# A recommendation tower on one core: row numbers made one chunk ahead, and seven of ten gathers placed one by one among GpSimd's arithmetic

### What does this kernel compute?

```python
# B = 512 rows of the batch, F = 39 embedding tables, D = 16
e = stack([tbl_f[ids[:, f]] for f in range(39)], axis=1)      # [512, 39, 16]
h = x = e
for W, b in ((W0, b0), (W1, b1), (W2, b2)):                   # 128 outputs each
    z = einsum('bfd,bgd->bfgd', x, h)
    cur = relu(einsum('bfgd,fgl->bld', z, W) + b)
    h, direct = cur[:, :64], cur[:, 64:]                      # last layer: direct = cur
    outs.append(direct)
z = concatenate(outs, axis=1).sum(-1)
h = maximum(concatenate([z, dense_ctx], axis=1) @ W_top1 + b_top1, 0)
h = maximum(h @ W_top2 + b_top2, 0)
y = h @ W_top3
```

### What does the change do?

GpSimd adds `ids` and `bases` into `rows_sb` one chunk ahead of the gathers that read it (the first three chunks have a tile of their own, `rows_first`). In the loop, gathers 0 to 2 stay at the start of a chunk, gathers 3 and 4 follow layer 1's low part, and gathers 5 to 9 stand one by one behind the products and low parts that follow. SyncE's list is not touched.

```diff
+            def make_rows(i, q):
+                if not known(i, 1):
+                    pool.wait_ge(gathered[q], i * (NG * 16))
+                pool.tensor_tensor(rows_sb[:, q, :], ids_sb[:, bass.ds((i * 2 + q) * NG, NG)],
+                                   bases_sb[:], ALU.add).then_inc(rows_ready, 1)
+
             def begin_gather(i, q):
                 if not known(i, 0):
                     pool.wait_ge(xT_written[q], i * (3 * 16))
-                pool.tensor_tensor(rows_sb[:, q, :], ids_sb[:, bass.ds((i * 2 + q) * NG, NG)],
-                                   bases_sb[:], ALU.add).then_inc(rows_ready, 1)
-                pool.wait_ge(rows_ready, i * 2 + (q + 1))
                 pool.sem_inc(gathers_begun, 1)
+                pool.wait_ge(rows_ready, 1 if known(i * 2 + q, 0, 1, 2) else i * 2 + (q - 1))
+                pool.sem_inc(gathers_begun, 1)
...
             pool.wait_ge(ids_in, 32)
+            pool.tensor_tensor(rows_first[:], ids_sb[:, 0:3 * NG].rearrange("p (c g) -> p c g", g=NG),
+                               bases_sb[:].unsqueeze(1).to_broadcast([P, 3, NG]), ALU.add).then_inc(rows_ready, 1)
             for c in range(3):
                 begin_gather(c // 2, c % 2)
-                gather(c % 2, range(NG))
+                gather(c % 2, range(NG), rows_first[:, c, :])
+            make_rows(1, 1)
...
                         begin_gather(1, 1)
                         gather(1, range(NG))
+                        make_rows(2, 0)
...
                     if gathers:
                         begin_gather(i + 1 + q, 1 - q)
-                        gather(1 - q, range(0, 3))
+                    gather_next(0, 3)
                     if not known(c, 1):
                         rest_b(1, c, 1)
-                    if gathers:
-                        gather(1 - q, range(3, NG))
+                    gather_next(3, 5)
                     if known(c, 1):
...
                     else:
                         if not last:
                             product(c + 2, 1)
+                            gather_next(5, 6)
                             rest0(pool, c + 2, 0)
+                            gather_next(6, 7)
                         rest_b(2, c, 1)
                         if not last:
+                            gather_next(7, 8)
                             product(c + 2, 2)
+                            gather_next(8, 9)
                             rest0(pool, c + 2, 1)
+                            gather_next(9, NG)
                         rest_b(2, c, 3)
+                    if gathers and not known(c, CHUNKS - 4):
+                        make_rows(i + 2, q)
                     if not last:
                         product(c + 2, 3)
```

More of the change, by code:

```diff
@@ L87, in build @@
         rows_sb = sb("rows_sb", [P, 2, NG], I32)
+        rows_first = sb("rows_first", [P, 3, NG], I32)
         emb = sb("emb", [P, 2, NG, D])
@@ L402, in begin_gather, with gather @@
                     pool.wait_ge(xT_written[q], i * (3 * 16))
-                pool.tensor_tensor(rows_sb[:, q, :], ids_sb[:, bass.ds((i * 2 + q) * NG, NG)],
-                                   bases_sb[:], ALU.add).then_inc(rows_ready, 1)
-                pool.wait_ge(rows_ready, i * 2 + (q + 1))
                 pool.sem_inc(gathers_begun, 1)
-            def gather(q, gathers):
+                pool.wait_ge(rows_ready, 1 if known(i * 2 + q, 0, 1, 2) else i * 2 + (q - 1))
+                pool.sem_inc(gathers_begun, 1)
+            def gather(q, gathers, rows=None):
+                rows = rows_sb[:, q, :] if rows is None else rows
                 for g in gathers:
@@ L413, in gather @@
                         out=emb[0:n, q, g, :], out_offset=None, in_=table,
-                        in_offset=bass.IndirectOffsetOnAxis(ap=rows_sb[0:n, q, g:g + 1], axis=0),
+                        in_offset=bass.IndirectOffsetOnAxis(ap=rows[0:n, g:g + 1], axis=0),
                     ).then_inc(gathered[q], 16)
@@ L465, in pair, with gather_next @@
                         continue
+                    def gather_next(n0, n1):
+                        if gathers:
+                            gather(1 - q, range(n0, n1))
                     if gathers:
                         begin_gather(i + 1 + q, 1 - q)
-                        gather(1 - q, range(0, 3))
+                    gather_next(0, 3)
                     if not known(c, 1):
                         rest_b(1, c, 1)
-                    if gathers:
-                        gather(1 - q, range(3, NG))
+                    gather_next(3, 5)
                     if known(c, 1):
                         product(3, 1)
+                        gather_next(5, 6)
                         rest_b(2, 1, 1)
+                        gather_next(6, 7)
                         rest0(pool, 3, 0)
+                        gather_next(7, 8)
                         product(3, 2)
+                        gather_next(8, 9)
                         rest_b(2, 1, 3)
+                        gather_next(9, NG)
                         rest0(pool, 3, 1)
```

### What does the profiler show before the change?

One profiled execution on the slowest core, in us unless ns is written; L12 is line 12 of the kernel. 1 busy time (PEld: TensorE's weight loads), 2 busy tenths in 40 slices (PEclk: granted clock), 3 DMA queues, 4 the chain that ended last, 5 costly groups with the idle time before them and its releaser, 6 DMA issues.

```text
span 645.8 us, 7691 instructions
## 1 busy us (share of the span) xinstructions
PE 602.6 (93%) x1949; PEld 368.9 (57%) x1949; DVE 543.7 (84%) x495; ACT 300.2 (46%) x347; POOL 494.4 (77%) x331
## 2 busy tenths in 40 slices
PE   0665999999999999999999999999999999999998
PEld 0222655556565666666566656566666666665553
DVE  0443987997989899998999899989999899989882
ACT  0312454544545463635455454536364554544433
POOL 6765798998989897989889898989898974902120
PEclk9985999999999999999999999999999999999999
DMA  7679598896977869696969889796969596947500
GB/s 229 153 183 259 171 258 228 193 243 151 241 209 207 248 162 259 149 249 156 261 143 247 203 206 245 169 255 156 258 150 251 155 251 177 214 112 178 147 1 0
DMA packets 101717, 124.75 MB, mean 193 GB/s; under 512 B 41531, under 2 KB 44475, under 8 KB 101446
## 3 DMA queue, kind: packets, MB, share of 16 engines
q1 hardware_dynamic: 96582, 123.29, 73.0%
q0 software_dynamic: 5120, 1.29, 1.8%
HBM read 121.55 MB, written 2.98 MB: 193 GB/s over the span
## 4 chain that ended last, share of the span: by engine, by line
PE 75%; POOL 14%; issue 4%; DMA 2%; SPq 2%; DVE 1%; ACT 1%; POOLq 0%; ACTq 0%
PE acc L709 35%; PE acc L685 28%; PE acc L670 10%; POOL emb L412 7%; POOL hl L257 3%; POOL z L249 3%; POOL hlb L430 2%; DMA xrep<-xT 1%; PE zs L781 1%; SPq L320 1%; DMA emb<-table,rows_sb 1%; SPq L342 1%; PE zs L729 1%; DVE zs L507 1%; DVE zf L507 1%
## 5 line engine op out<-in xcount | busy, mean ns | idle before, releaser
L685 PE MATMUL acc<-hl,w_sb 128*128 128x512 f32 x640 | 237.7, 493 | 1.7 <-ACT hl L829 1.7
L507 DVE TENSOR_TENSOR zf<-xrep,h 128x1024 f32<-128x1024 f32 x160 | 194.2, 1214 | 48.1 <-ACT h L799 30.7
L412 POOL DMA_INDIRECT emb<-table,rows_sb x160 | 165.3, 1033 | 55.4 <-issue 41.4
L829 ACT CAST hl<-zs 128x1024 fp32r<-128x1024 f32 x112 | 113.6, 1014 | 175.8 <-DVE zs L507 134.8
L685 PEld LDWEIGHTS acc<-hl,w_sb 128*128 128x128 f32 x640 | 121.3, 190 | 95.4 <-issue 63.7
L709 PE MATMUL acc<-zf,w1f_sb 128*128 128x512 f32 x320 | 155.7, 610 | 13.8 <-DVE zf L507 13.8
L430 POOL TENSOR_TENSOR hlb<-zb,hlb 128x1024 fp32r<-128x1024 f32 x48 | 114.1, 2377 | 53.6 <-ACT hlb L822 53.4
L709 PE MATMUL acc<-zf,w2f_sb 128*128 128x512 f32 x320 | 151.0, 594 | 1.7 <-DVE zf L507 1.5
L535 DVE TENSOR_TENSOR hl<-zs,hl 128x1024 fp32r<-128x1024 f32 x112 | 136.6, 1220 | 8.5 <-ACT hl L829 8.2
L507 DVE TENSOR_TENSOR zs<-xrep,h 128x1024 f32<-128x1024 f32 x112 | 136.9, 1222 | 0.0
L257 POOL TENSOR_TENSOR hl<-z,hl 117x1024 fp32r<-117x1024 f32 (+1 forms) x57 | 120.6, 2119 | 3.0 <-ACT hl L811 2.8
(11 more groups left out here) (41 smaller groups left out, 147.2 us busy)
## 6 DMA issues: line engine op xcount, KB each, us to landing
xrep<-xT SPq DMA_DIRECT2D x304, 256.0 KB, 5.2
xb<-xT SPq DMA_DIRECT2D x112, 234.0 KB
xrep<-xT SPq DMA_DIRECT2D x32, 128.0 KB
xa<-xT SPq DMA_DIRECT2D x16, 234.0 KB
emb<-table,rows_sb POOLq DMA_INDIRECT x160, 5.2
xT<-emb SPq DMA_DIRECT2D x16, 72.0 KB, 2.3
pre_dram<-xrep SPq DMA_DIRECT2D x1, 1024.0 KB, 6.5
xrep<-pre_dram SPq DMA_DIRECT2D x1, 1024.0 KB, 9.4
```

What stands on the lines that cost most here:

```text
L412: pool.indirect_dma_start(out=emb[0:n, q, g, :], out_offset=None, in_=table, in_offset=bass.IndirectOffsetOnAxis(ap=rows_sb[0:n, q, g:g + ...
L507: dve.tensor_tensor(dst, in0, h_of[layer][:].unsqueeze(1).to_broadcast([P, H, CN]), ALU.mult).then_inc(made, 1)
L685: mm = pe.matmul(bank[:], w[:, part_w, g, u, :], parts[:, part_z, u, :], start=False, stop=(stop and u == H - 1))
L829: act.copy(hl[:, made[0] % HL_RING, 0], zs[:, made[0] % 2]).then_inc(hi_made, 1)
```

### How long did it take before?

| what | value |
|---|---|
| median time of 3 runs | 647.32 us |
| the profiled execution's own time | 647.63 us |
| its span in the profile | 645.8 us |
| TensorE busy | 602.6 us (93%) |
| VectorE busy | 543.7 us (84%) |
| GpSimd busy | 494.4 us (77%) |
| ScalarE busy | 300.2 us (46%) |
| the core's 16 DMA queues' mean rate | 193 GB/s |
| the chain that ended last | TensorE 75%, GpSimd 14%, issue 4% |

### Did it help?

New time over old: 1.2205, so slower.

The changed kernel takes 790.29 us (median of 4 runs, 789.16 to 791.19), the kernel before 647.33 us (median of 4). The ratio is 1.2205, 95% interval 1.2186 to 1.2224: 143 us slower. The profiled execution took 790.95 us, its span is 789.1 us.

The account below looks back on a forecast made before the run. A loop through GpSimd's gathers and SyncE's store and loads, 43.5 us against TensorE's 35.4, was taken as 7.5 us more a chunk; eleven to twelve rounds, less about 3 us, plus a slow entry, gave about +85: 732 us (700 to 755).

Parts of the forecast that it names:

- TensorE had no gap from 150 us on: TensorE takes all 35.39 us of a chunk from about 150 us; GpSimd's 2 us a chunk saving pays only earlier.
- The late loads would start 12 us later than before: On SyncE, the last gather ends near 345.5, the store starts at 348, late loads at 350 instead of 337.64.
- 5 us of slack: Late loads could start about 5 us later before layer 1's third product on TensorE, at 350.49, would wait.
- The loop's length: GpSimd's products, low parts and gathers, then SyncE's store and loads to landing: 43.5 us a chunk against 35.4.
- product's start to the last gather's end: GpSimd's two products, three low parts and five gathers after layer 0's loads land: about 17.5 us.
- gather's landing to the store: Between the last gather's end on GpSimd and SyncE's store: landing 2.6 us.
- store, late loads, layer 0's loads, all issues: SyncE's issues in the loop: store 1.6 us, late loads 9.8, layer 0's loads 8.
- layer 0's last issue to the product's start: Landing of layer 0's loads, before GpSimd's product can start: 4 us.
- Issues may be faster when DMA has been idle: SyncE's load issues might shorten, so the growth was taken as 7.5 us a chunk.
- A slow entry: Extra time on entering the loop, included without a size of its own in the about +85 us.
- GpSimd's early saving: GpSimd's work saved in the early stretch, where it sets the pace: about 3 us off the total.
- The other side: Slack covers the later store, TensorE stays saturated, only the early stretch gains: 643 us; chance of over 0.2% faster 0.04.

### Why the direction was right and the size was not

The kernel went from 647.33 to 790.29 us, 143 us slower. The prediction said 732 us (700 to 755), 85 us slower. It named the loop that the runs bear out; what failed is the loop's length, and after it the cost of entering it, and the size was short by 58 us.

The main cause: the change puts the last of a chunk's ten gathers behind a product that waits for layer 0's loads. SyncE's store of the gathered rows waits for that gather, and the late loads (thirteen transfers of layers 1 and 2's inputs) and then layer 0's next loads (eight transfers) stand behind the store in SyncE's order. This closes a loop of 46.91 us a chunk, where TensorE alone had set 35.2 to 35.4. Eleven such rounds make 129 of the 143 us, the first store's delay 18, and 4 come back at the end. With the kernel before, holding the store alone on SyncE, with no gather moved, gave 709.39 us and 40.33 us a round; moving three gathers forward within the changed kernel, so that the last ends 6.8 us sooner, gave 704.07 us and 39.67 us a round.

Point by point:

- *TensorE had no gap from 150 us on, so what GpSimd saves can pay only before that, a few us in all.* The first half held. With row numbers made ahead and the gathers left in one block the kernel took 647.14 us, ratio 0.9995 (0.9979 to 1.0011): the few us did not come.
- *The late loads would start 12 us later than before, against 5 us of slack.* Right in kind. In the first round of the loop the store went from 122.35 to 140.58 us and VectorE then waited 8.9 us for a late load.
- *The loop's length, from the landing of layer 0's loads over five gathers and the arithmetic between them, the store, the late loads and layer 0's next loads to their landing: 43.5 us, taken as 42.9.* This is the step that failed: it measured 46.91. Means of the eleven rounds, in us:

| term | predicted | measured |
|---|---|---|
| product's start to the last gather's end | 17.5 | 18.55 |
| gather's landing to the store | 2.6 | 1.60 |
| store, late loads, layer 0's loads, all issues | 19.4 | 20.09 |
| layer 0's last issue to the product's start | 4 | 6.67 |
| sum | 43.5 | 46.91 |

- The largest miss is the landing of layer 0's loads. No row stood behind the 4 us, which fit loads that land alone; these are issued right behind thirteen late loads, while DMA is busy at a share of 0.97 and 251 GB/s from 331 to 354 us. When the late loads were put ahead of the store, and so out of this place (705.86 us), the landing was 3.3 to 5.4 us, 4.0 in the mean. Where they stayed in this place it was 6.2 in the mean with three gathers moved forward, and 6.0 with the store alone held.
- GpSimd's stretch is 1.05 us longer, nearly all of it in the first product, which took 3.33 us where 2.4 were assumed: it now starts with VectorE's own product of layer 0, as both wait for the same loads.
- *Issues may be faster when DMA has been idle*, for which 0.6 us a round was taken off: they were not. The late loads' issue took 9.7 to 9.8 us from the second round on, layer 0's 8.0; one round of the kernel before has 9.75 and 8.0.
- *A slow entry, and about 3 us off for GpSimd's early saving.* The second mis-sized step: the first store of the loop came 18.2 us late by itself, and nothing was saved early. GpSimd waited 3.64 us for layer 0's loads with all five moved gathers behind them, and 4.89 us for ScalarE's high part with four of them behind it, and the last gather ended at 139.18 instead of 119.82. From GpSimd's timeline of the changed kernel:
```profile
125.12 2.38 POOL L440 TENSOR_TENSOR hlb<-zb,hlb 128x1024 fp32r<-128x1024 f32 x1 [4.89 <-ACT hlb L851]
...
138.26 0.92 POOL L422 DMA_INDIRECT emb<-table,rows_sb  x1 [0.16 <-issue]
```

Of the 58 us missed, (11.71 - 7.5) x 11 = 46 are the rounds' size (11.71 us is what a round grew by, 7.5 what was forecast), and the other 12 the late first store, less the 4 us given back at the end.

- *The other side: the slack covers the later store, 643 us.* It did not; the last gather ended some 19 us later against 5 us of slack.

TensorE's granted clock was 0.93 to 0.96 of full (2.4 GHz) in the rounds, 1.00 before. It did not set the time: TensorE is 10% of the chain that ended last, in a round of 47 us it is busy for 40, and with the store alone held the rounds of 40.33 us came at a clock of 1.00. How much of the rounds' length the clock adds was not tried by itself.

### What carries over to other kernels?

Before moving a transfer later in one engine's order, follow it into the queue that waits for it, and list what stands behind that wait in order: here 21 loads stood behind one store. If one of them feeds an instruction ahead of the moved transfer, there is a loop, and what its length exceeds the old iteration by is the price on every iteration; time each term of it in the state it will have then (a landing right behind a burst of loads, not alone). GpSimd's saving of 1 us an iteration was worth nothing here, where TensorE was saturated.

### What did the runs show of the hardware?

How long the same transfer took to land depended on what else was in flight. In the changed kernel SyncE's store went out 1.4 to 1.7 us after the last gather's end, with DMA nearly idle (share 0.03 in the round read); with the late loads put ahead of the store, and so in flight (share 0.90), it went out 5.2 to 6.4 us after it, from the second round on. The Trainium skill, "DMA: Bandwidth & Descriptors", section "Issuing engines are not separate DMA queues", says that transfers of all engines run on the same 16 DMA engines and interleave; these two figures agree.

GpSimd's product of layer 0 took 3.3 us instead of 2.4 when VectorE's product of layer 0 was running. VectorE's timeline and GpSimd's of the changed kernel, at two places:
```profile
307.68 1.23 DVE L250 TENSOR_TENSOR z<-xb,xa 117x1024 f32<-117x1024 f32 x1 [2.10 <-DMA xb<-xT]
...
115.92 3.46 DVE L250 TENSOR_TENSOR z<-xb,xa 117x1024 f32<-117x1024 f32 x1 [1.93 <-DMA xb<-xT]
```
```profile
307.81 3.34 POOL L250 TENSOR_TENSOR z<-xb,xa 117x1024 f32<-117x1024 f32 x1 [13.40 <-DMA xb<-xT]
...
115.89 2.40 POOL L250 TENSOR_TENSOR z<-xb,xa 117x1024 f32<-117x1024 f32 x1 [3.64 <-DMA xb<-xT]
```
At 307.7 VectorE starts first and GpSimd takes 0.9 us longer; at 115.9 GpSimd starts first and VectorE takes 3.46 instead of 1.23 us. VectorE's other products, with one operand in PSUM, ran beside GpSimd at 1.22 us, and GpSimd's product beside them took 2.38 us (at 365.51). The Trainium skill, "SBUF — State Buffer", section "SBUF: two separate sides", has this as a port pair that one engine locks for a whole instruction, the one that starts first, where VectorE reads two SBUF inputs and GpSimd reads SBUF too; both places agree. In the kernel before, a gather that began at 326.91, while that product of VectorE ran (326.64 to 327.86), took 1.77 us instead of 0.94.
